# Attention, routing and experts in one block, with PE's idle waits in the drain filled by unread transposes

## The diff under test

The two blocks become one, so no barrier stands between them; waits on the routing's semaphores and on the constants take its place, and the tiles of the expert stage are laid by address over attention tiles that are done. In the drain the last batch's normalised x goes to a tile of its own, its second half is transposed into another PSUM bank, and that half is copied by DVE. The table of picked values is loaded in two parts during the drain and not after the experts. Two of the four loads of the experts' outputs go to ACT's queue. The output is stored as (batch, partition, 2, 512), so each partition's run is 4 KB, and is put in order on the host. At five places in the drain PE runs transposes of the identity into a bank that nobody reads, 68 in all.

The diff is shown without changes of indentation.

```diff
+        self.pk = self.over("pk", SLOTS * HID + NG * KC * P + 3 * TT * D, [P, NG, T])
+        self.p_in = sem("p_in")
...
-        pr = sb("pr", [P, 2, TT, T])
+    early_at = nc.sbuf_base
         pT = sb("pT", [P, 4, TT, T])
+    oT = sb("oT", [P, 2, KC, T], F32R)
+    late_at = nc.sbuf_base
+    pr = sb("pr", [P, 2, TT, T])
...
+    x2_end = pr[:].rearrange("p a c t -> p (a c t)").rearrange("p (t n) -> p t n", t=TT)
...
             sh.load_biases(sp, w1, w2)
+        sp.wait_ge(p_out, 16 * (NG - 1))
+        sp.dma_start(sh.pk[:, 0:NG - 1, :], picked_dram[:, 0:NG - 1, :]).then_inc(sh.p_in, 16)
             sp.wait_ge(x2_out, 16 * B)
             sp.wait_ge(o_mm, 2 * B)
             pieces_to(6, 7, 12)
             sp.wait_ge(p_out, 16 * NG)
             pieces_to(13)
+        sp.dma_start(sh.pk[:, NG - 1, :], picked_dram[:, NG - 1, :]).then_inc(sh.p_in, 16)
...
+                    if b < B or i == 0:
                         copy(x2T[(k - 1) % GB][:, 2 * i:2 * i + 2, :].rearrange("p a t -> p (a t)"), M[:, :]).then_inc(x2T_out, 1)
...
                     if s == 12 and fin:
+                    if b < B:
                         after(dve, x2_out, 16 * b)
                         norm_apply(b - 1, x2[:, q, :, :], ln2, n2_step, n2_out)
+                    else:
+                        after(dve, turned, H * B)
+                        norm_apply(b - 1, x2[:, q, :, :], ln2, n2_step, n2_out, x2_end)
...
+                if s == 14 and b == B:
+                    after(dve, x2T_mm, 2 * B)
+                    after(dve, m_out, 16 * (NG - 1))
+                    nc.vector.tensor_copy(x2T[GB - 1][:, 2:4, :].rearrange("p a t -> p (a t)"),
+                                          TP[1][:, :]).then_inc(x2T_out, 1)
...
+        def keep_warm(count):
+
+            for _ in range(count):
+                turn(TP[0][:, 0:P], ident[:], ident[:])
...
+                if s == 3 and b == B + 1:
+                    keep_warm(24)
                     if s == 3 and routing:
...
+                if s == 5 and b == B + 1:
+                    keep_warm(6)
...
                     if s == 14 and fin:
+                    if b < B:
                         after(pe, x2T_out, 2 * (b - 1) + 1)
                         turn_tiles(x2[:, q, :, :], 1, x2T_mm)
+                    else:
+                        after(pe, pT_act, 8 * B)
+                        after(pe, pT_dve, 8 * B)
+                        turn_tiles(x2_end, 1, x2T_mm, TP[1])
+                if s == 15 and b == B:
+                    keep_warm(6)
...
+                if s == 13 and b == B:
+                    after(pe, pT_act, 8 * B)
+                    keep_warm(20)
                     if s == 13 and fin:
                         after(pe, n2_out, 2 * b)
...
             run_batches(pe, step)
+        keep_warm(12)
...
-        block = st.enter_context(nc.Block())
+    block = place.block
...
+        sp.wait_ge(place.x2_done, NG)
             for i in range(EARLY, SLOTS):
                 sh.load_piece(sp, w1, w2, 1, 1, i - PER)
             with sp.Fori(1, NP) as i:
                 expert(i * 2, 0)
                 expert(i * 2 + 1, 1)
-            sp.dma_start(pk[:], picked_dram).then_inc(jt.p_in, 16)
             for n in range(2):
                 sp.wait_ge(stored[n], 16 * (NP - 1))
-            for k in range(GB):
-                sp.dma_start(outs[E * k:E * k + E - 2, :, :],
-                             outs_dram[0:E - 2, NG * k:NG * k + NG, :]).then_inc(outs_in, 16)
+        load_outs(sp, 0)
+        load_outs(sp, 1)
...
-            with act.Fori(1, NP) as i:
+        with act.Fori(1, NP - 1) as i:
                 expert(i * 2, 0, i)
                 expert(i * 2 + 1, 1, i)
+        expert(E - 2, 0, NP - 1)
+        for n in range(2):
+            act.wait_ge(stored[n], 16 * (NP - 1))
+        load_outs(act, 2)
+        load_outs(act, 3)
+        expert(E - 1, 1, NP - 1)
             for b in range(B):
-                act.wait_ge(y_sum, place(b, TT - 1) + 1)
-                act.dma_start(out[b].rearrange("(t p) n -> p t n", p=P), xr[:, b, :, :]).then_inc(x_out, 16)
+            act.wait_ge(y_sum, slot_of(b, TT - 1) + 1)
+            act.dma_start(out[b], xr[:, b, :, :]).then_inc(x_out, 16)
...
             dve.wait_ge(sh.m_in, 32)
+        dve.wait_ge(place.merged_done, NG)
```

More of the change, by code:

```diff
@@ L646, in step @@
                         after(dve, x2_out, 16 * b)
                         norm_apply(b - 1, x2[:, q, :, :], ln2, n2_step, n2_out)
-                    if s in (0, 1) and ahead:
-                        after(dve, x_in, 16 * (b + 3))
-                        norm_sums(b + 2, s, xt, ln1, n1_sum, n1_mom)
-                    if s == 4 and ahead:
-                        norm_step(b + 2, ln1, n1_guess, n1_step)
-                    if s == 7 and ahead:
-                        norm_apply(b + 2, xt, ln1, n1_step, n1_out)
@@ new lines, in step @@
+                    else:
+                        after(dve, turned, H * B)
+                        norm_apply(b - 1, x2[:, q, :, :], ln2, n2_step, n2_out, x2_end)
+                if s in (0, 1) and ahead:
+                    after(dve, x_in, 16 * (b + 3))
+                    norm_sums(b + 2, s, xt, ln1, n1_sum, n1_mom)
+                if s == 4 and ahead:
+                    norm_step(b + 2, ln1, n1_guess, n1_step)
+                if s == 7 and ahead:
+                    norm_apply(b + 2, xt, ln1, n1_step, n1_out)
@@ new lines, in step @@
+                if s == 14 and b == B:
[3 more added lines that the diff above has]
+                                          TP[1][:, :]).then_inc(x2T_out, 1)
+                if s == 0 and has(b, GB + 1, B + 2) and k == 1:
+                    after(dve, lg_out, g)
+                    nc.vector.reduce_max(rt[:, 0:1], lg[:], axis=AX.X, negate=True).then_inc(r_max, 1)
@@ new lines, in step @@
+                if s == 1 and has(b, GB + 1, B + 2) and k == 1:
+                    done = N_RDVE * (g - 1)
+                    after(dve, r_exp, g)
+                    nc.vector.reciprocal(rt[:, 2:3], rt[:, 1:2]).then_inc(r_dve, 1)
+                    after(dve, r_dve, done + 1)
+                    nc.vector.tensor_scalar(lg[:], lg[:], rt[:, 2:3], None, ALU.mult).then_inc(r_dve, 1)
+                    after_apart(dve, r_dve, done + 2, passed)
+                    nc.vector.max(top8[:], lg[:]).then_inc(r_dve, 1)
+                    after(dve, p_out, 16 * (g - 1))
+                    after(dve, r_t, g - 1)
+                    after_apart(dve, r_dve, done + 3, passed)
+                    nc.vector.match_replace(picked[:], top8[:], lg[:], 0.0).then_inc(r_dve, 1)
+                    after(dve, r_dve, done + 4)
+                    nc.vector.tensor_tensor(picked[:], lg[:], picked[:], ALU.subtract).then_inc(r_dve, 1)
@@ new lines, in low_weights @@
+        def low_weights(n):
+            for k in (0, KH):
+                dve.wait_ge(split_hi, 2 * n + 1 + k // KH)
+                nc.vector.scalar_tensor_tensor(weights[n][:, 1, k:k + KH, :], raw[n][:, k:k + KH, :],
+                                               SCALE if n == 0 else 1.0, weights[n][:, 0, k:k + KH, :], ALU.mult,
+                                               ALU.subtract).then_inc(split_lo, 1)
+        dve.wait_ge(x_in, 16)
+        for t in range(TT):
+            norm_sums(0, t, xt, ln1, n1_sum, n1_mom)
@@ new lines, in _ @@
+        norm_step(0, ln1, n1_guess, n1_step)
+        norm_apply(0, xt, ln1, n1_step, n1_out)
+        both_halves(0, 0, xT, xT_mm, xT_hi, xT_lo)
+        both_halves(0, 1, xT, xT_mm, xT_hi, xT_lo)
+        for n in range(3):
+            low_weights(n)
+        dve.wait_ge(tanh_out, 2)
+        step(-1, -1, 3)
+        low_weights(3)
+        dve.wait_ge(pack_in, 16)
+        for kk in range(KC):
+            last = nc.vector.tensor_copy(bv_wide[:, kk, :], bv_col[:, kk:kk + 1].broadcast_to([P, P]))
@@ new lines, in _, with turn_tiles, project_T, project @@
+        last.then_inc(setup_v, 1)
+        for b in range(0, B + 2):
+            step(b, b // GB, b % GB)
+    @block.tensor
+    def _(pe):
+        mm, turn = nc.tensor.matmul, nc.tensor.transpose
+        HALVES = ((0, 0), (0, 1), (1, 0))
+        def turn_tiles(src, i, done, bank=M):
+            for c in range(2):
+                for t in range(TT):
+                    last = turn(bank[:, T * c + P * t:T * c + P * t + P], src[:, t, P * (2 * i + c):P * (2 * i + c) + P],
+                                ident[:])
+            last.then_inc(done, 1)
+        def project_T(w, act_T, i, c, done):
+            for n, (hw, ha) in enumerate(HALVES):
+                for k in range(KC):
+                    last = mm(A[i][:, T * c:T * c + T], w[:, hw, k, P * (2 * i + c):P * (2 * i + c) + P],
+                              act_T[:, ha, k, :], start=(n == 0 and k == 0), stop=(n == 2 and k == KC - 1))
+            if c == 1:
+                last.then_inc(done, 1)
+        def project(w, act_T, i, half, done):
```

(195 more changed lines are left out.)

1403 lines of the change are left out of this document (614 added, 789 removed).

## What the kernel has to compute

```python
# B=32 batches, T=256 tokens, D=512; 16 heads of 32; E=32 experts, HID=2048, top K=8 tokens per expert
x = x + tanh(g_xattn) * attention(layernorm(x), ctx, ctx, Wq, bq, Wk, bk, Wv, bv, Wo, bo)
z = layernorm(x)
probs = softmax(z @ gate_w.T + gate_b, axis=tokens)        # (B, T, E)
vals, idx = top_k(probs over tokens, 8)                    # per batch and expert
merged = sum_k z[idx] * vals                               # (B, E, D)
h = gelu([merged, 1] @ w1[e])                              # w1: (E, 513, 2048)
o = [h, 1] @ w2[e]                                         # w2: (E, 2049, 512)
ffn = scatter_add(idx, o * vals)                           # (B, T, D)
x = x + tanh(g_ffn) * ffn
```

## Where the time went without the edit

| | us |
|---|---|
| median of 3 runs | 2138.28 |
| profiled execution | 2135.9 |
| its span | 2134.1 |
| PE, DVE, ACT busy | 1836.6, 1230.3, 958.5 |

### Profiler output for the unedited kernel

One profiled execution on the slowest core, in us unless ns is written; L12 is line 12 of the kernel. 1 busy time (PEld: TensorE's weight loads), 2 busy tenths in 40 slices (PEclk: granted clock), 3 DMA queues, 4 the chain that ended last, 5 costly groups with the idle time before them and its releaser, 6 DMA issues. The chain is left out here.

```text
span 2134.1 us, 38526 instructions
## 1 busy us (share of the span) xinstructions
PE 1836.6 (86%) x13626; PEld 1301.4 (61%) x13626; DVE 1230.3 (58%) x2500; ACT 958.5 (45%) x3070; POOL 148.0 (7%) x196
## 2 busy tenths in 40 slices
PE   6999999999999999999999999867767667666673
PEld 5788888888878888888888888722111111111132
DVE  6788788788878888888878878621000000000043
ACT  4667666666666666666666666620000000000000
POOL 0010011010010010011001101100000000000000
PEclk9999999999999999999999999979888888888865
DMA  7566566656555666556656665869999999999999
GB/s 218 121 167 152 131 162 160 152 141 160 148 152 143 159 156 154 142 146 164 157 132 158 160 150 131 247 260 421 431 426 424 428 429 424 428 432 426 424 353 380
DMA packets 106440, 519.93 MB, mean 244 GB/s; under 512 B 22989, under 2 KB 23117, under 8 KB 82190
## 3 DMA queue, kind: packets, MB, share of 16 engines
q1 hardware_dynamic: 85718, 460.68, 66.1%
q0 software_dynamic: 11856, 40.38, 5.5%
q10 hardware_dynamic: 8704, 16.78, 2.1%
HBM read 344.99 MB, written 38.40 MB: 180 GB/s over the span
## 5 line engine op out<-in xcount | busy, mean ns | idle before, releaser
L394 ACT ACTIVATE pr<-S,negmax 128x256 f32<-128x256 f32 x1024 | 476.8, 472 | 443.1 <-DVE negmax L597 438.0
L597 DVE TENSOR_REDUCE negmax<-S 128x2 f32<-128x512 f32 x512 | 351.5, 687 | 184.1 <-PE S L757 181.0
L767 PE MATMUL TP<-ident,pr 128*128 128x128 f32 x2048 | 307.3, 272 | 1.0 <-ACT pr L394 0.7
L1056 PE MATMUL OP<-ring,hT 128*32 128x512 f32 x1024 | 172.4, 834 | 100.9 <-DMA ring<-L_ffn_w_in 98.5
L767 PEld LDWEIGHTS TP<-ident,pr 128*128 128x128 f32 x2048 | 235.9, 140 | 2.0 <-issue 1.0
L718 PE MATMUL A<-cT,w_k 128*128 128x256 f32 x1536 | 216.1, 291 | 4.3 <-DVE cT L542 3.0
L718 PE MATMUL A<-xT,w_q 128*128 128x256 f32 x1536 | 216.5, 291 | 3.8 <-DVE w_q L678 3.8
L757 PE MATMUL S<-k_stack,q_stack 128*128 128x256 f32 x1024 | 209.8, 287 | 7.7 <-issue 3.3
L727 PE MATMUL A<-w_o,oT 128*128 128x512 f32 x768 | 209.4, 408 | 0.7 <-DVE oT L588 0.6
L727 PE MATMUL A<-w_v,cT 128*128 128x512 f32 x768 | 208.4, 407 | 0.0
L394 ACT ACTIVATION_READ_ACCUMULATOR pr<-S,negmax 128x1 f32 x1024 | 203.8, 199 | 0.0
(11 more groups left out here) (123 smaller groups left out, 2194.2 us busy)
## 6 DMA issues: line engine op xcount, KB each, us to landing
ring<-L_ffn_w_in SPq DMA_DIRECT2D x136, 1024.0 KB, 27.4
ring<-L_ffn_w_in SPq DMA_DIRECT2D x30, 4096.0 KB, 34.6
q_stack<-qk SPq DMA_DIRECT2D x512, 128.0 KB, 2.3
k_stack<-qk SPq DMA_DIRECT2D x512, 128.0 KB, 2.4
xt<-x_in SPq DMA_DIRECT2D x32, 512.0 KB, 3.5
ct<-ctx_in SPq DMA_DIRECT2D x32, 512.0 KB, 3.8
x<-x_in POOLq DMA_DIRECT2D x32, 512.0 KB, 4.9
x_scratch<-x POOLq DMA_DIRECT2D x32, 512.0 KB, 3.3
```

The costliest lines, as they stand in the source:

```text
L394: last = nc.scalar.activation(pr[:, s % 2, q, :], S[s % 2][:, T * q:T * q + T], ACT.Exp, bias=negmax[:, s % 2, q:q + 1], accum_out=den[:, ...
L597: nc.vector.reduce_max(negmax[:, s % 2, :], S[s % 2][:, :].rearrange("p (q t) -> p q t", q=TT), axis=AX.X, negate=True).then_inc(maxed, 1)
L767: last = turn(TP[hh % 2][:, T * kt + P * qt:T * kt + P * qt + P], pr[:, hh % 2, qt, P * kt:P * kt + P], ident[:])
L1056: last = mm(OP[n][B * c:B * c + B, :], hT[:, n, s, B * c:B * c + B], ring[:, PER * n + KC + c, D * s:D * s + D], start=(s == 0), stop=(s = ...
```

## Expected

From about 1437 us the DMA engines were taken to bound the kernel, streaming weights at 427 GB/s. 2138.3 - 12 (drain) - 2.5 (table) - 2 (output rows) = 2121.8, so 2122 us; range 2113 to 2130.

## Timing with the edit

Run time stayed within half a per cent, down by 0.32%.

The changed kernel took 2132.28 us (median of 20 runs, 2126.80 to 2139.35) beside 2139.16 us for the kernel before (20 runs, 2136.61 to 2145.39): a ratio of 0.9968, 95% interval 0.9960 to 0.9976, so 6.9 us faster where 16.3 were forecast. On a second occasion it took 2128.70 us (6 runs, 2124.64 to 2134.34) beside 2137.23, a ratio of 0.9956 (0.9941 to 0.9972). The two intervals overlap.

The account below looks back on a forecast made before the run.

Parts of the forecast that it names:

- The block boundary and the store of x2: Drain: first expert no longer waits after the copy, -3.1 us; last norm no longer waits for x2's store, -1.8.
- Taking the two transposed halves on two engines and in two banks: Drain, last batch's transposed halves: splitting them over engines and banks saves about 1 us more.
- The clock in the drain: Drain: with the clock kept up, matmuls at 1416 to 1424 save 1.8 us, logits matmuls 1.8, transposes 0.7.
- the first expert's h matmuls: End of the drain: with the clock kept up, 5.78 us at clock 0.69 fall near 3.8, -2.0.
- the 12 forecast: Drain: sum of the savings from store, banks, block boundary and clock, about -12 us.
- The filler transposes fit in waits that exist: 0: Drain: the added filler transposes fit in existing waits and cost 0 us.
- The loads of the experts' outputs on ACT's queue: End of the experts: two loads of outs moved to ScalarE's queue change no bytes, 0 us.
- The picked table: End of the kernel: the table's 1.05 MB, moved into the drain, is gone from the stream, -2.5 us.
- 4 KB output rows: Output stores: 4 KB runs replace 2 KB; 43.7 us would be 39.3 at the weights' rate, half counted, -2.
- a clock that stays low: Drain: if the clock stays low despite fillers, 6 of the 12 us are lost, giving 2128 us.
- Fillers in front of real matmuls and a combine delayed by the late loads: Drain and combine: half-clock fillers and late outs loads give back all 16 us and more, 2144; slower has chance 0.02.

## Looking back

### Why the prediction was wrong

The kernel became faster, by 6.9 us (2139.16 to 2132.28) on the first occasion and 8.5 (2137.23 to 2128.70) on the second, where 16.3 had been forecast. The main cause of the measured outcome is the one that was named: the expert stage is bound by a weight stream of 427 GB/s, and the stream's reloads begin sooner. From the attention's last reciprocal to the first w1 load behind expert 0 it was 44.2, 43.0 and 44.0 us in three executions with the old drain and 35.1 and 34.3 in two of the changed kernel, 9.0 us less. The steady stretch from 1460 to 1988 us moved 427 GB/s in both. What failed is the size of several terms, above all those that rest on TensorE's clock.

- **The block boundary and the store of x2, forecast 3.1 and 1.8 us: right.** From the last copy of the routing to the first expert's matmul it was 3.57 us and is 0.67, so 2.9. The last norm started 3.38 us after the moments were ready and now starts 1.72 after, so 1.7. Taking the two transposed halves on two engines and in two banks, forecast 1, gave 1.1: from the norm to the logits' first matmul it was 4.8 us and is 3.7.
- **The clock in the drain, forecast 3.6 us for the logits and the merge, 0.7 for transposes: the step that failed.** It took for granted that fillers keep the clock at full. In the first execution the granted clock was 0.51 from 1410.4 to 1413.8 us and 0.54 from 1420.9 to 1424.4, though TensorE was busy throughout both. The merge ran at nearly the old pace: from the copy of the picked values to the copy of the merged tokens it was 4.09 us and is 3.73. In three further executions with fillers it was 2.43 us on the second occasion, 4.09 with 2 KB output rows and 4.10 with all loads of the experts' outputs on SyncE's queue, so in three of four the merge gained 0 to 0.4 us of the 1.8 forecast for it. From the logits' first matmul to the copy of their result it was 3.7 us and is 2.8, 0.9 for 1.8, and the transposes gave about 0.1 for 0.7. The six fillers ahead of the logits took 1.48 us and ended about 0.5 us after the copies that the logits wait for, so they stood in front of real work. On the second occasion the clock held at 1.00 and the merged tokens were ready 2.7 us sooner, but the first expert then waited 2.1 us for a reload of an earlier group's merged tokens, issued while the engines were full of weights. Only the first expert's h matmuls brought what was forecast: 5.78 us became 3.64. (The clock of 0.69 beside them in the forecast is that of the 7 us to 1437.3; over the 5.78 us themselves it was 0.62.) Together the drain gave 9 us for the 12 forecast. In the first execution the 3 that are missing are those of the logits, the merge and the transposes; in the second the wait for the reload took most of what they gave.
- **"The filler transposes fit in waits that exist: 0" and their worth at the end.** Taking all of them out put the first w1 load 3 to 5 us later: 39.8 us after the last reciprocal, and 38.5 with all loads of the experts' outputs on SyncE's queue too. That leaves 4 to 5 us of the drain's 9 to the boundary, the store and the second bank. In the traces the end came 3.8 and 1.9 us later for first loads that were 5.1 and 3.2 us later. The timed runs show no clear loss: without fillers 2130.86 us, ratio 0.9964 to the kernel before, where the full change had 0.9968 and 0.9956; with all loads of the outputs on SyncE's queue 2129.23 us without fillers, ratio 0.9951, and 2127.59 with them, ratio 0.9946, 1 us apart with an uncertainty of about 4. Part of the difference lies in the stretch from the first w1 load to the last w2 issue, 566.2 and 566.4 us without fillers and 566.0 to 567.8 with them. A likely reason is that a load which is issued before its predecessors have landed gains nothing by that; no run tried it.
- **The loads of the experts' outputs on ACT's queue, forecast 0: a wait that was left out, and a small price.** They stand in no order behind the weights there and are mixed with the last w2 pieces, which wait on SyncE's queue. Expert 31's o matmuls waited 12.7 us for their weights, with all loads on SyncE's queue 5.2; in the kernel before the same edit raised the wait from 3.2 to 8.9 us. The price at the end is 1.8 us by the traces of the changed kernel (127.7 for 125.9 us from the last w2 issue), but 0.1 to 1.2 when counted from the last reciprocal, and no more than 0.4 in the traces of the old one. The timed runs leave it between nothing and some 5 us: the ratio with all loads on SyncE's queue, 0.9946, is 4.7 us below that of the first occasion and 2.1 below that of the second, the latter within the noise, and the edit made alone in the old code had 1.0007 (0.9997 to 1.0018). In the traces the price is far less than the wait. The Trainium skill's page DMA: Bandwidth & Descriptors, section Queues, rings and completion order, says that each DMA engine goes round between the queues that have work; the longer wait for SyncE's pieces agrees.
- **The picked table, forecast 2.5 us, and 4 KB output rows, 2.** Both are behind the last w2 issue, where the changed kernel needed 3.2 us less (127.8 for 131.0). With 2 KB rows put back the stores flowed at 406 GB/s in place of 420 and the stretch grew by 1.5 us; the timed runs (ratio 0.9962) can't tell it from none. The table was not moved by itself: with 1.5 for the rows and 1.8 lost to the queue, 3.5 are left to it by subtraction, against the 2.5 that its bytes take at 427 GB/s.

Two dangers that the forecast named came about in part. It put a clock that stays low at 6 us of the drain's 12, and 3 were lost. Fillers in front of real matmuls and a combine delayed by the late loads were to give back all 16 us; the fillers cost 0.5 us once, and the combine came 6.4 us later after the last w2 issue, for the price above.

In sum the profiled executions give 9.0 us in the drain, less 1.0 in the steady stretch, and 3.2 behind it, 11.3 us before rounding, of the 16.3 forecast. To compare this with medians, take a common end of the attention at 1396.5 us, about the mean of all nine traces. The old code's span would be 2137.2 and the changed one's 2125.9, and 1.8 us between span and device time makes that 2139.0 and 2127.7. The second occasion's medians, 2137.2 and 2128.7, are within 2 us of it, and the same sum for each of the six other kernels is within 1.3 us of its median. It does not fit the first occasion, where the changed kernel's median was 4.6 us above this and its runs spread over 12.5 us; the profiled one was the fastest of them (2126.80 us), so no trace shows where the others lost their time. A slower attention stage through the new order of its tiles is ruled out beyond some 3 us: the kernel before with that order alone took 2138.64 us, ratio 1.0002 (0.9988 to 1.0016). Another effect of the change on the attention is not: its last reciprocal came at 1395.0 us on average in three executions with the old code and at 1397.1 in six with the new, too few to tell from chance. What made the first occasion slower stays open, and so does why the clock fell in one drain and not in the other. The second PSUM bank and the table were not tried alone.

### What to carry to other kernels

When a stream of transfers bounds the next stage, price a shorter chain before it by when the stream's first blocked load is issued, and expect less than that at the end: with the fillers out that load came 5.1 and 3.2 us later and the traced end 3.8 and 1.9. After shortening a chain look for the next thing that ends it: here a reload that had been hidden became the wait as soon as the clock held. A late, small load on another queue is not free: it delays the pieces queued elsewhere, so keep it in order behind them unless it is wanted first. Here the reader's wait grew from 5.2 to 12.7 us, and the traced end moved by 2 us at most.

### What the runs showed of the hardware

**Loads to few partitions take the engines at half rate.** The four loads of the experts' outputs write 480 KB each to 30 partitions. In the kernel with all four behind the last w2 pieces on one queue, the DMA engines are fully busy and move about half of the 427 GB/s:

```profile
2030.00:2034.00 4.00, 0.00 (x0) 0.00 (x0) 0.31 (x1) 0.00 (x0) 0.00 (x0) 0.78 1.11 225
2034.00:2038.00 4.00, 3.26 (x16) 0.90 (x20) 0.00 (x0) 0.00 (x0) 0.00 (x0) 0.50 1.02 221
2038.00:2042.00 4.00, 3.46 (x22) 0.66 (x14) 0.50 (x1) 0.00 (x0) 0.00 (x0) 0.87 0.97 190
```

The 12 us at 225, 221 and 190 GB/s move 2.54 MB, which take 6.0 us at 427, so some 6 us of the stream are lost in these windows. The kernel before slows down there too, to 294 GB/s from 2030 to 2045 us at a share of 1.05. The Trainium skill's page SBUF — State Buffer, section Door 1: The DMA port swizzle, gives 8 of 16 ports and about 218 GB/s for partitions 0 to 31; the rows agree.

**The fillers hold the clock in some executions only.** With the same instructions the granted clock fell to half twice in one execution of the drain and not at all from 1410 to 1424 us in another. The first one, at its two slow stretches:

```profile
1410.40:1413.80 3.40, 3.40 (x24) 2.42 (x26) 0.69 (x1) 0.60 (x1) 0.00 (x0) 0.51 0.22 88
1420.90:1424.40 3.50, 3.50 (x22) 1.20 (x14) 0.00 (x0) 0.60 (x1) 0.02 (x1) 0.54 0.75 304
```

In both executions TensorE had been idle for 2.3 us before the last norm's transposes, so that wait does not tell them apart. The attention's end shows the same. The windows of its last batch, in the kernel before and in the changed kernel on the second occasion:

```profile
1390.00:1397.00 7.00, 5.77 (x48) 3.90 (x44) 3.93 (x7) 4.69 (x14) 0.02 (x1) 1.00 0.91 346
```

```profile
1390.00:1397.00 7.00, 6.26 (x40) 4.22 (x39) 3.27 (x6) 4.60 (x14) 0.00 (x0) 0.65 0.21 50
```

The last half batch, from the reciprocal before the last to the last, took 13.8 us in the first and 17.9 in the second. Two of nine profiled executions took 13.8 us, one of each code, and seven took 16.6 to 18.0. Cut into windows of 4 us, the clock was 1.00 from 1376 to 1404 us in those two, and in each of the seven it fell to between 0.50 and 0.76 in at least one window. A difference of 3 us between two spans can be this alone, which is why the stretches above are counted from the last reciprocal.

**A store that others wait for took longer behind an early load.** In the changed kernel the early load of the picked table went out at 1399.63 us, ahead of the last store of x2. That store, issued at 1406.84, freed the next three pieces of weights at 1413.45, 6.6 us later, where it was 3.66 in the kernel before, and in between the engines ran dry. It took 4.9 to 7.0 us in the six traces with the new code and 3.2 to 3.7 in the three with the old. That the table's load is the reason was not tried alone. A window of the changed kernel:

```profile
1412.00:1414.00 2.00, 2.00 (x19) 0.98 (x22) 0.07 (x1) 0.00 (x0) 0.00 (x0) 0.52 0.03 12
```
